# Moving one of five low-half subtractions from VectorE to GpSimd in a fused attention block

## The diff under test

Chunk 0 of `p_lo` is made by GpSimd too, between chunk 4 of the pair before and chunk 1 of the same pair; VectorE makes no chunk. The loops over `LOW_POOL` and `LOW_DVE`, the waits of `pv` and the wait of the exponential follow from the two tuples.

```diff
-    LOW_POOL, LOW_DVE = (1, 2, 3, 4), (0,)
+    LOW_POOL, LOW_DVE = (0, 1, 2, 3, 4), ()
```

## What the kernel has to compute

```python
xn = _layernorm(x, axis=-1)
q = einsum('ntc,hdc->nhtd', xn, w_q)   # k, v likewise
a = einsum('nhtd,nhsd->nhts', q, k) / sqrt(64)
a = softmax(where(causal, -inf, a), axis=3)
y = einsum('nhts,nhsd->nthd', a, v).reshape(n, t, -1) @ w_o
s = einsum('btd,dm->btm', xn, Win) + bin_
h = relu(s[..., None] * W1 + b1)
g = einsum('btmh,mh->btm', h, W2) + b2
x = x + y + (einsum('btm,md->btd', g, Wout) + bout)
```

## Baseline

| what | value |
|---|---|
| time, median of 3 runs | 677.85 us (677.84 to 679.88) |
| time of the profiled execution | 679.47 us |
| its span | 677.6 us |
| TensorE busy | 612.9 us, 90% |
| VectorE busy | 594.2 us, 88% |
| ScalarE busy | 555.5 us, 82% |
| GpSimd busy | 454.5 us, 67% |
| mean granted TensorE clock | 0.974 |
| chain that ended last | VectorE 35%, TensorE 34%, SyncE's queue 13%, DMA 8%, issue 8% |

### Its profile

The page is one execution under the profiler, slowest core; times in us unless marked ns, Lnnn a source line. Parts: engine busy times, 40 slices in busy tenths (PEclk is TensorE's granted clock), DMA queues, the critical chain, the costliest instruction groups (busy, mean ns, idle before and its releaser), DMA issues.

```text
span 677.6 us, 21209 instructions
## 1 busy us (share of the span) xinstructions
PE 612.9 (90%) x7312; PEld 420.0 (62%) x7312; DVE 594.2 (88%) x1949; ACT 555.5 (82%) x1107; POOL 454.5 (67%) x521
## 2 busy tenths in 40 slices
PE   3368999999999999999999999999999999999784
PEld 1025676667666776677756766677666666667562
DVE  5787999999999999999989999899999989899732
ACT  3238898879988898889988899789988799789771
POOL 3005697758876687658876587658876588667882
PEclk9769999999999999999999999999999999999897
DMA  8432333343234343434334333433343234423200
GB/s 252 96 93 49 87 85 79 84 95 94 66 95 95 78 102 74 96 92 101 77 81 94 80 93 82 94 84 85 87 94 88 71 96 95 95 68 91 49 2 16
DMA packets 67595, 58.27 MB, mean 86 GB/s; under 512 B 8608, under 2 KB 67104, under 8 KB 67488
## 3 DMA queue, kind: packets, MB, share of 16 engines
q1 hardware_dynamic: 67488, 56.91, 35.0%
HBM read 4.32 MB, written 2.10 MB: 9 GB/s over the span
## 4 chain that ended last, share of the span: by engine, by line
DVE 35%; PE 34%; SPq 13%; DMA 8%; issue 8%; POOL 1%; ACT 1%; DVEq 0%; POOLq 0%
DVE approx L625 11%; PE job L722 11%; PE score L722 9%; DMA stack<-qk 8%; PE y L722 6%; PE approx L722 5%; DVE qk L595 5%; SPq L322 4%; SPq L321 4%; DVE y L652 3%; DVE mx L625 3%; DVE v_lo L589 3%; DVE yT L598 3%; DVE mx L632 2%; PE job L757 2%
## 5 line engine op out<-in xcount | busy, mean ns | idle before, releaser
L391 POOL TENSOR_TENSOR p_lo<-p,p_hi 128x512 f16<-128x512 f32 x256 | 305.5, 1195 | 157.3 <-ACT p_hi L477 157.2
L625 DVE CUSTOM_DVE_ANT_0 approx<-approx,maskb 128x512 f32<-128x512 f32 (+3 forms) x512 | 242.8, 507 | 26.9 <-PE approx L722 24.8
L470 ACT ACTIVATE p<-score 128x512 f32<-128x512 f32 x320 | 192.3, 601 | 62.7 <-PE score L722 59.1
L722 PE MATMUL score<-stack 128*128 128x512 f16 (+7 forms) x1024 | 223.7, 302 | 0.5 <-ACT p L470 0.4
L477 ACT ACTIVATE p_hi<-p 128x512 f16<-128x512 f32 x320 | 204.3, 639 | 1.7
L722 PE MATMUL y<-v_hi,p_hi 128*128 128x65 f16 x1280 | 150.6, 195 | 4.3 <-POOL p_lo L391 2.4
L722 PE MATMUL y<-v_lo,p_hi 128*128 128x64 f16 x1280 | 150.7, 194 | 0.0
L722 PE MATMUL y<-v_hi,p_lo 128*128 128x65 f16 x1280 | 150.5, 194 | 0.0
L722 PE MATMUL approx<-stack 128*128 128x512 f16 (+3 forms) x512 | 124.2, 305 | 25.1 <-DMA stack<-qk 20.0
L722 PEld LDWEIGHTS y<-v_hi,p_hi 128*128 128x128 f16 x1280 | 120.6, 98 | 22.5 <-issue 3.2
L722 PEld LDWEIGHTS y<-v_lo,p_hi 128*128 128x128 f16 x1280 | 119.2, 99 | 8.5 <-issue 0.5
(11 more groups left out here) (78 smaller groups left out, 965.9 us busy)
## 6 DMA issues: line engine op xcount, KB each, us to landing
stack<-qk SPq DMA_DIRECT2D x384, 128.0 KB, 2.5
xs<-x_dram SPq DMA_DIRECT2D x8, 256.0 KB, 5.6
out_dram<-res SPq DMA_DIRECT2D x8, 256.0 KB, 2.6
stack<-mrow SPq DMA_DIRECT2D x64, 2.0 KB
w_raw<-wqT_dram SPq DMA_DIRECT2D x1, 512.0 KB, 4.0
w_raw<-wkT_dram SPq DMA_DIRECT2D x1, 512.0 KB, 5.9
w_raw<-wvT_dram SPq DMA_DIRECT2D x1, 512.0 KB, 6.8
w_raw<-wo_dram SPq DMA_DIRECT2D x1, 512.0 KB, 8.1
```

The source lines that it names most:

```text
L391: pool.tensor_tensor(p_lo[:, p % 2, s], p32[:, p % 2, s], p_hi[:, p % 2, s], ALU.subtract).then_inc(p_lo_pool, 1)
L470: nc.scalar.activation(p32[:, p % 2, c * 512:(c + 1) * 512], score_bank[(CH * p + c) % 2][:, :], ACT.Exp, scale=SCALE).then_inc(exp_done, 1)
L625: last = V.tensor_tensor_reduce(src[:, at:at + w], src[:, at:at + w], maskb[:, T - w:T], 1.0, LOWEST, ALU.add, ALU.max, mx[:, b, h * TT + ...
L722: return nc.tensor.matmul(o, l, r, start=start, stop=stop)
```

## Measured

The kernel now needs 0.73% more time.

The changed kernel takes 682.94 us (682.73 to 683.59) against 677.85 us (676.91 to 679.88) of the kernel before, measured beside it: a ratio of 1.0073, with a 95% interval of 1.0049 to 1.0096. It is slower, by about 5 us. The profiled execution spans 681.1 us, 3.5 us more than the one before.

What follows compares the result with a forecast made beforehand. The prediction took no single engine to bound the kernel, the chain of waits passing between TensorE and VectorE. It summed 677.85 - 10 + 3 = 671 us, range 661 to 682, with 0.62 for faster by over 0.3%.

Steps and rivals of the forecast that it cites:

- The gain of 10 us: VectorE rid of its 64 subtractions (44 us): line 645 holds under 13.6 us of the chain, 10 us taken as gained.
- The new one should fall into its idle gaps: GpSimd's added subtraction fits its idle time, since its high half is there before GpSimd asks for the next chunk.
- the way to the other side: Dense pairs reach about 10.0 us; 16 lose 0.3 us each, plus 3 us at the ends: 686 us; slower had 0.19.
- The average room, 68.4 of 80 us: GpSimd in the middle 80 us: 59.14 us busy plus about eight subtractions of 1.158 us gives 68.4 us.
- The fill and the drain: GpSimd is on the path there; one or two more subtractions, with some lag in dense pairs, cost about 3 us.

## Review

### Why the prediction was wrong

The prediction was 671 us, faster; measured was 682.94 us against 677.85, slower by 0.73% (0.49% to 0.96%). The main cause: 24 of the 64 subtractions that went to GpSimd, those of pairs 2, 3 and 4 of each batch, are made where GpSimd or VectorE has no room. With these 24 given back to VectorE and the other 40 left on GpSimd, the kernel takes 0.9993 (0.9971 to 1.0015) of the time before. Pair 2's subtraction collides with VectorE's normalisation of the next batch; those of pairs 3 and 4 make GpSimd late in the slots with three feed-forward units. With only pair 2's given back the ratio is 1.0034 (1.0014 to 1.0055), with only those of pairs 3 and 4 given back 1.0035 (1.0011 to 1.0059).

**The gain of 10 us was the largest mis-sized term.** It stood for what VectorE gains by being rid of its subtractions. It was bounded by the share of the chain of waits that VectorE's subtraction held (less than 13.6 us) and taken nearly whole. With VectorE's subtractions dropped and nothing put on GpSimd, the kernel gained 0.33% (0.09% to 0.57%), 2.2 us. A piece of a chain gives its length only while no other chain is nearly as long. Here one was: without the subtractions the chain's VectorE share fell from 35% to 19%, and TensorE rose from 34% to 46%, SyncE's queue and DMA together from 21% to 27%. VectorE spent 51.0 us instead of 24.8 waiting for the approx products, those of q and k that give the row maxima. These wait for the copies of q and k, which SyncE issues as soon as VectorE has read k; in the program that read stands ahead of the subtraction. So within a slot the read of k starts the transfers before the subtraction can delay anything. That this loop is what paces the slots was read from the program and the traces and not tried by itself. The cost on GpSimd's side was too small as well: the prediction had 3 us for it, and if the two effects simply add, it was 5.1 + 2.2, about 7.3 us, an estimate.

**"The new one should fall into its idle gaps" was true for GpSimd and wrong for the pair of engines.** GpSimd idled for about 1.9 us or more at one place of each of seven batches, and there VectorE normalises the next batch with four instructions: the first waited out the GpSimd subtraction ahead of the gap (0.58 to 0.72 us), the other three took 0.33 us each. After the change GpSimd's next subtraction starts in that gap. In six of the seven batches its recorded start lies about 0.05 us behind that of the fourth instruction; in the other it lies 0.015 us behind that of the third. In four batches the instruction so met took about 1.28 us and ended 0.08 us after the subtraction. In three it took 0.34 us, and the subtraction 1.30 us instead of 1.16. The Trainium skill's page "SBUF — State Buffer", section "Who interferes with whom", says that a tensor_scalar of VectorE can enter a mode that takes the pair of ports it shares with GpSimd, and that the second to come is then blocked for the whole instruction of the first. The trace agrees, with 1.28 us against 0.33; which of the two came first can't be read from the recorded starts, as the instruction that was held up is the one recorded as earlier. By that section a tensor_tensor with both inputs in SBUF contends with GpSimd's reads too, and the trace before the change agrees: VectorE's own subtraction took up to 1.13 us where its median was 0.69. This collision the change took away, and GpSimd's subtraction fell from 1195 to 1160 ns in the mean. That the normalisation carries part of the loss was tried directly: with it left out of the loop (the first batch's normalised tokens then stand for all eight), the change cost 1.8 us (0.22%) over the kernel before with it left out, instead of 0.73%.

**The dense slots, those with three feed-forward units, were named as the way to the other side, and priced in the wrong place.** The prediction put about 10.0 us of GpSimd's work and waits into such a slot of 9.7 us, as the unlikely case. GpSimd did run with no idle time but its own 0.18 us between dependent steps, for some 20 us in one batch (from 311 to 331 us), and then TensorE began its products when chunk 4 of `p_lo` ended. The loss fell in the slot behind the dense ones, which took 10.28 us instead of 9.45 in batch 1 and 10.10 instead of 9.37 in batch 4. In these two slots TensorE's products waited 0.51 and 0.49 us for `p_lo`; outside the first 75 us and the drain they never did so in the kernel before, nor with the subtractions of pairs 3 and 4 given back to VectorE. The same slots show a second collision. At their end a small tensor_scalar of VectorE (128x8) finishes the row maxima. It ended 0.03 us after the GpSimd subtraction beside it, and took 1.15 us instead of 0.59 in both slots; 0.05 us behind it TensorE transposed the maxima. So of the 0.8 and 0.7 us that these slots lost, about 0.56 lies in this instruction, and the rest came before it; no run separates the two. The average room, 68.4 of 80 us, was about right (67 us were measured) and said nothing about these slots.

**The fill and the drain**, with some lag in the dense slots, had 3 us for all lateness, as places where GpSimd is on the path. In the chain before GpSimd has no piece in the first 62 us, so this holds for the drain alone. In the traced executions the fill lost nothing (the maxima of the first slot were transposed at 58.54 us, before at 58.48), and the drain behind the last transpose took 36.0 us instead of 35.5.

How the loss divides between the two causes is known only roughly: giving either back leaves 0.34% or 0.35%, but leaving the normalisation out leaves 0.22% with an uncertainty of 0.26%. Why GpSimd's lateness makes TensorE wait in some batches and not in others stays open, and so does why a normalisation instruction held up by 0.95 us lengthens its slot in some batches only.

### What to carry to other kernels

Before work moves to an engine with idle time, look at what its neighbour runs in those very gaps, and at the densest stage instead of the average: here three of eight pairs held the loss, within 0.22%. The share that an operation has in the chain bounds what removing it can give; a run that drops the operation and puts nothing in its place tells how much of that is real (2.2 us here, of the 11.7 us to which VectorE's subtractions add up in the chain before). Work of this kind can be moved for some pairs only: with five of eight on GpSimd the time was the same as before, within 0.3%.

### What the runs showed of the hardware

A 0.33 us VectorE instruction and a GpSimd subtraction whose recorded starts lay about 0.05 us apart met in seven batches of one execution: in four the VectorE instruction took about 1.28 us, in three GpSimd's took 1.30 instead of 1.16. In one of the four it was the third of four short instructions that was held (1.26 us), and the fourth ran behind it in 0.33. Size did not protect an instruction: the 128x8 tensor_scalar of the row maxima took 0.17 us at its fastest and up to 0.97 us before the change and 1.15 after, ending 0.03 us after the GpSimd subtraction beside it in slot 4. VectorE's low half of k and q (line 595), which reads one operand from PSUM, was not held up: it stayed at 0.67 to 0.69 us in both traces, while GpSimd's subtractions ran beside it.
